# Graph attention and an expert layer on one core: split products in the attention part, w0 alone on a DMA queue, new orders of the queues

## The chip, the cores and the metric

The kernel runs on one core of a Trainium2 chip. The metric is the device time of one execution in microseconds (us); lower is better. TensorE is called PE here, VectorE DVE, ScalarE ACT, GpSimd POOL and SyncE SP. Each engine works off its own queue in the order in which it is written; semaphores tie the queues together.

## The reference, cut to what matters

There are four graphs of 256 nodes (B = 4, N = 256), and the rows of x have 256 values.

```python
def gat_layer(x, adj, W, a_self, a_neigh, b):
    feat = einsum('nf,hfo->hno', x, W)
    e = leaky_relu(attn_self[:, :, None] + attn_neigh[:, None, :], 0.2)
    e = e + MASK_VAL * (1.0 - adj)[None]           # MASK_VAL = -1e10
    out = einsum('hnm,hmo->hno', softmax(e), feat) + b[:, None, :]
    return elu(heads_side_by_side(out))
x = x + tanh(g_xattn) * gat(gat(ctx, layernorm(x)), layernorm(x))
# experts: 1024 rows, 8 experts of width 128, the best 2 of each row
logits = tanh(xt @ Wg1.T) @ Wg2.T ; scores = softmax of the top 2, else 0
h = silu(xt @ Wup + bup) ; down = h @ Wdown + bdown ; out = sum_e scores * down
x = x + tanh(g_ffn) * experts(layernorm(x))
```

The "adjacency" is the normalised x, so the mask term of up to 1e10 makes the softmax pick one node of each row, the one with the largest x. The kernel uses this: a layer of attention becomes a gather of rows.

## The kernel before, in words

For each graph b the kernel finds the largest x of each row (`rows_top`, DVE), writes a 0/1 matrix of it (`rows_onehot`, DVE for graph 0, POOL for 1 to 3), transposes that on PE (`turn`) and copies it out (`turned`), and multiplies it with itself (`twice_part`), because two layers gather twice. The copy of that product is `source` (DVE, graph 0) or `source_next` (ACT, `source_copy`). Beside this run the two layers: `feat0` (PE), then elu as `minus0` and `exp0` (ACT) and `elu0` (DVE), which gives h1; `feat1` (PE, two halves t for each graph, plus a bias product), `minus1` and `exp1` (ACT), `elu1` (DVE), which gives z. `gather` (PE) multiplies `source` with z, and `gated` (DVE) adds the gated result to x, giving xa.

Then come the layernorm statistics of xa (`dve_stats`), the inverse root on POOL (`row_power`: veps, nmean, rstd, shift), xn (`dve_norm` on DVE for row tile 0 of graph 0, `act_norm` on ACT for the others), the transposition `pe_xt`, its split in two fp32r parts (`act_xt`, `dve_xt`), the gate (`pe_gate`, `dve_gate_sum`, `act_gate`, `dve_logits`, `act_diff`) and the scores (`dve_route` for graph 0, then `pe_score`, `dve_scores`).

The expert part is a loop over 32 steps i (4 graphs of 8 experts), written out on every engine (`pe_experts`, `act_experts`, `dve_experts`). PE does `pe_up(i)`, `pe_pick(i - 8)` (spreads the score), `pe_down(i - 11)`; ACT `act_silu(i)` and `act_hid(i - 8)`; DVE `dve_weigh(i - 8)` and `dve_weigh_lo(i - 9)`. Every product of the expert part is made of three fp32r products of a high and a low part. Its weights are split in quarters (`wup_part`, `wdown_part`): the high parts on ACT or DVE, the low ones on POOL. Each engine's loop takes a table of extra work by step; what is left of the attention of graphs 2 and 3 stands there:

```python
pe_experts(pe, 0, {1: [lambda: gather(2), lambda: turn(3)], 3: [lambda: twice_part(3)], 5: [lambda: gather(3)]})
```

PSUM banks are shared: `pe_up` writes banks 4 and 5, and bank 5 also holds gather(1), so `pe_up(1)` waits for `gated(1)`. `pe_pick(0)` waits for `dve_scores(0)`.

The attention products (`feat0`, `feat1`, `gather`) are fp32 products. The profile shows each as two MATMUL records, while an fp32r product is one.

Loads are issued by SP (x in four parts, the rest of ctx, small, wup, wdown and others) and by ACT (ctx of graphs 0 and 1, w0, the bias, w1). PE begins with 16 products on ones (`WARM_MMS`).

## Time and profile before

| | us |
|---|---|
| median of 3 runs | 96.76 (96.25 to 98.41) |
| the profiled execution, its own time | 96.08 |
| span of the profiled execution | 94.3 |
| PE busy | 84.5 |
| DVE busy | 67.1 |
| ACT busy | 53.3 |
| POOL busy | 44.0 |

The span is the stretch from the first to the last instruction that the profile shows; the execution's own time is 1.8 us longer. Busy times are sums over the span; they say little about a single stretch, and the windows and the chain of waits say more. The granted clock of PE is full in all slices of the page.

### The profile page before, as it was taken

The page shows a single profiled execution, that of the slowest core. Times are in us where ns is not written, and L with a number is a line of the kernel's source. Part 1 is how long each engine was busy: PE and PEld are TensorE (multiplying, and loading weights), DVE is VectorE, ACT ScalarE, POOL GpSimd, SP SyncE. Part 2 cuts the span into 40 slices and gives each one's busy share as a digit, 9 for nine tenths or more (in the row PEclk, how much of TensorE's full clock was granted, in tenths as well). Part 3 has the DMA queues.
Part 4 walks back from the last instruction along what each step waited for, and adds up shares of the span by engine and source line. Part 5 has one row for each costly group of instructions (what it writes and reads, how often), then busy time and mean ns, then how long its engine had stood idle before and what let it go on. Part 6 is the DMA issues. An engine that isn't in the chain of part 4 may idle for free.

```text
span 94.3 us, 1971 instructions
## 1 busy us (share of the span) xinstructions
PE 84.5 (90%) x621; PEld 79.0 (84%) x621; DVE 67.1 (71%) x206; ACT 53.3 (57%) x128; POOL 44.0 (47%) x100
## 2 busy tenths in 40 slices
PE   4979999779989689999999999999999999999800
PEld 4956878579878578989999899999999999999700
DVE  5856968365599939999799639877438766889530
ACT  0539695398790770539781969855536555443100
POOL 7921959737028504989760000767100888810000
PEclk9999999999999999999999999999999999999999
DMA  1999970000000000000000000030000030003021
GB/s 33 337 309 423 410 276 0 0 0 7 3 0 0 0 0 0 7 0 3 0 3 0 7 0 0 0 111 3 7 0 0 0 111 0 0 0 113 9 73 63
DMA packets 3339, 5.44 MB, mean 58 GB/s; under 512 B 474, under 2 KB 2684, under 8 KB 3068
## 3 DMA queue, kind: packets, MB, share of 16 engines
q1 hardware_dynamic: 2952, 4.74, 14.5%
q10 hardware_dynamic: 372, 0.53, 1.7%
q8 instruction: 7, 0.11, 0.5%
q14 instruction: 8, 0.07, 0.2%
HBM read 4.21 MB, written 1.05 MB: 56 GB/s over the span
## 4 chain that ended last, share of the span: by engine, by line
PE 52%; DVE 27%; issue 5%; DMA 4%; ACT 4%; POOL 1%; DVEq 1%; ACTq 1%
PE bank L850 6%; PE bank L714 5%; PE bank L759 5%; PE bank L715 5%; PE bank L719 5%; PE bank L761 5%; PE bank L760 5%; DMA w_sb<-in_w 4%; DVE hid_lo L1064 4%; PE bank L874 4%; DVE stat L966 3%; PE bank L734 3%; DVE wdown_hi L1199 2%; DVE xa L1148 2%; DVE hid L1056 2%
## 5 line engine op out<-in xcount | busy, mean ns | idle before, releaser
L504 ACT ACTIVATE act_sb<-bank,small_sb 128x256 f32<-128x256 f32 x32 | 15.1, 472 | 13.8 <-PE bank L719 13.6
L1056 DVE TENSOR_TENSOR hid<-act_sb,bank 128x256 f32<-128x256 f32 x32 | 13.3, 418 | 10.3 <-PE bank L734 8.5
L512 ACT CAST hid_hi<-hid 128x256 fp32r<-128x256 f32 x32 | 13.0, 405 | 11.1 <-DVE hid L1056 9.8
L759 PE MATMUL bank<-wdown_hi,hid_hi 128*128 128x256 f32 x64 | 18.3, 286 | 0.3 <-ACT hid_hi L512 0.3
L714 PE MATMUL bank<-xt_hi,wup_hi 128*128 128x256 f32 x64 | 18.0, 304 | 0.4 <-DVE xa L1148 0.3
L761 PE MATMUL bank<-wdown_hi,hid_lo 128*128 128x256 f32 x64 | 18.0, 281 | 0.0
L760 PE MATMUL bank<-wdown_lo,hid_hi 128*128 128x256 f32 x64 | 18.0, 281 | 0.0
L715 PE MATMUL bank<-xt_hi,wup_lo 128*128 128x256 f32 x64 | 16.6, 281 | 0.0
L1064 DVE TENSOR_TENSOR hid_lo<-hid,hid_hi 128x256 fp32r<-128x256 f32 x32 | 13.6, 425 | 0.3
L714 PEld LDWEIGHTS bank<-xt_hi,wup_hi 128*128 128x128 f32 x64 | 12.1, 189 | 1.0 <-DVE xa L1148 0.5
L719 PE MATMUL bank<-xt_lo,wup_hi 128*128 128x256 f32 x64 | 12.7, 280 | 0.0
L759 PEld LDWEIGHTS bank<-wdown_hi,hid_hi 128*128 128x128 f32 x64 | 12.1, 188 | 0.6 <-ACT hid_hi L512 0.5
L715 PEld LDWEIGHTS bank<-xt_hi,wup_lo 128*128 128x128 f32 x64 | 12.1, 189 | 0.0
L761 PEld LDWEIGHTS bank<-wdown_hi,hid_lo 128*128 128x128 f32 x64 | 12.1, 189 | 0.0
L760 PEld LDWEIGHTS bank<-wdown_lo,hid_hi 128*128 128x128 f32 x64 | 12.1, 188 | 0.0
L719 PEld LDWEIGHTS bank<-xt_lo,wup_hi 128*128 128x128 f32 x64 | 9.8, 188 | 0.0
L734 PE MATMUL bank<-score_t,pick 128*128 128x256 f32 x32 | 9.2, 286 | 0.1
L850 PE MATMUL bank<-w_sb,h 128*128 128x256 f32 x32 | 8.4, 388 | 0.2 <-DVE h L1133 0.2
L346 POOL CAST lidx_f<-lidx 128x4 f32<-128x4 uint32 x3 | 0.6, 189 | 16.9 <-DVE lidx L1008 16.9
L400 POOL TENSOR_TENSOR wup_lo<-wup_sb,wup_hi 128x512 fp32r<-128x512 f32 x4 | 5.2, 1304 | 6.4 <-ACT wup_hi L579 6.4
L394 POOL TENSOR_SCALAR onehot<-x_sb,top 128x256 bf16<-128x256 f32 x6 | 5.5, 925 | 5.1 <-DVE top L1117 5.1
L734 PEld LDWEIGHTS bank<-score_t,pick 128*128 128x128 f32 x32 | 6.0, 188 | 0.3 <-DVE score_t L1046 0.3
(145 smaller groups left out, 183.0 us busy)
## 6 DMA issues: line engine op xcount, KB each, us to landing
x_sb<-in_x SPq DMA_DIRECT2D x4, 256.0 KB, 4.1
wup_sb<-in_wup SPq DMA_DIRECT2D x1, 1024.0 KB, 7.1
wdown_sb<-in_wdown SPq DMA_DIRECT2D x1, 1024.0 KB, 9.3
out<-out_sb SPq DMA_DIRECT2D x3, 256.0 KB, 2.2
check_sb<-in_check_w SPq DMA_DIRECT2D x1, 320.0 KB
w_sb<-in_w ACTq DMA_DIRECT2D x1, 256.0 KB, 4.9
out<-out_sb SPq DMA_DIRECT2D x2, 128.0 KB, 2.5
ctx_sb<-in_ctx_t ACTq DMA_DIRECT2D x1, 128.0 KB, 3.6
```

What stands on the lines that cost most here:

```text
L504: nc.scalar.activation(act_out(n), bank[:, UP[n % 2], 0:N], ACT.Silu, bias=bup_sb[:, k % E:k % E + 1]).then_inc(silu_rdy, 1)
L512: nc.scalar.copy(hid_hi[:, n % HID_SLOTS, :], hid[:, n % 2, :]).then_inc(hid_hi_rdy, 1)
L714: nc.tensor.matmul(dst, wup_hi[:, c, cols], xt_hi[:, b, c, :], start=(c == 0), stop=False)
L715: nc.tensor.matmul(dst, wup_lo[:, c, cols], xt_hi[:, b, c, :], start=False, stop=False)
L719: mm = nc.tensor.matmul(dst, wup_hi[:, c, cols], xt_lo[:, b, c, :], start=False, stop=(c == C - 1))
L734: nc.tensor.matmul(bank[:, PICK[n % 2], 0:N], pick[:, e, :], score_t[:, b, :], start=True, stop=True).then_inc(pick_mm, 1)
L759: nc.tensor.matmul(dst, hid_hi[:, n % HID_SLOTS, part], wdown_hi[:, e, :], start=False, stop=False, skip_group_check=True)
L760: nc.tensor.matmul(dst, hid_hi[:, n % HID_SLOTS, part], wdown_lo[:, e, :], start=False, stop=False, skip_group_check=True)
L761: mm = nc.tensor.matmul(dst, hid_lo[:, n % HID_SLOTS, part], wdown_hi[:, e, :], start=False, stop=(e == E - 1), skip_group_check=True)
L850: nc.tensor.matmul(dst, h1[:, b, c, t * P:(t + 1) * P], w1_sb[:, c, :], start=(c == 0), stop=False)
L1056: nc.vector.tensor_tensor(hid[:, n % 2, :], act_out(n), bank[:, PICK[n % 2], 0:N], ALU.mult).then_inc(hid_rdy, 1)
L1064: nc.vector.tensor_tensor(hid_lo[:, n % HID_SLOTS, :], hid[:, n % 2, :], hid_hi[:, n % HID_SLOTS, :].bitcast(F32), ALU.subtract).then_inc( ...
```

## The change

1. ACT's queue loads only ctx of graph 0 and w0, and w0 without its 63 rows of zeros; DVE writes those zeros (`w0_zero`), and w0's load waits for that. The rest of ctx, w1 and the bias move to SP, behind x of graph 0 and ahead of x of graphs 1 to 3. WARM_MMS goes from 16 to 12.
2. Gathers 1 to 3: `source_copy` writes fp32r, z is split (`z_part` on ACT, `z_low` on DVE), and each fp32 product becomes two fp32r products.
3. Layer 1 of graphs 2 and 3: w1 and h1 are split (`w1_high` and `elu0_hi` on DVE, `w1_lo` and `h1_low` on POOL), and each fp32 product of `feat1` becomes three fp32r products.
4. veps and nmean move from POOL (`row_power`) to DVE (`dve_stats`).
5. New orders on all five queues.

```diff
-WARM_MMS = 16
+WARM_MMS = 12
 (sync)
             load_x(0)
+            sp.dma_start(ctx_sb[0:FIN, N:T], ctx_t[:, N:T]).then_inc(ctx2_ld, 16)
+            sp.dma_start(w1_sb[:], w1).then_inc(w1_ld, 16)
+            sp.wait_ge(bias_zero, 1)
+            sp.dma_start(bias_sb[0:33:32, :], bias_2).then_inc(bias_ld, 16)
             load_x(1)
-            sp.dma_start(ctx_sb[0:FIN, 2 * N:T], ctx_t[:, 2 * N:T]).then_inc(ctx2_ld, 16)
 (gpsimd)
-            for t in range(C, 4 * C):
-                (onehot of tile t)
+            rows_onehot(1)
+            pool.wait_ge(w1_hi_rdy, 1)
+            nc.gpsimd.tensor_tensor(w1_lo[:], w1_sb[:], w1_hi[:].bitcast(F32), ALU.subtract).then_inc(w1_lo_rdy, 1)
+            rows_onehot(2)
+            h1_low(2)
             wup_part(0)
             row_power(pool, 0, 0)
+            rows_onehot(3)
+            h1_low(3)
             wup_part(1)
             wup_part(2)
             wup_part(3)
             row_power(pool, 0, 1)
             wdown_part(0)
+            wdown_part(1)
             row_power(pool, 0, 2)
-            wdown_part(1)
             wdown_part(2)
+            wdown_part(3)
             row_power(pool, 0, 3)
-            wdown_part(3)
 (scalar)
-            act.dma_start(ctx_sb[0:FIN, 0:2 * N], ctx_t[:, 0:2 * N]).then_inc(ctx_ld, 16)
-            act.dma_start(w0_sb[:], w0).then_inc(w0_ld, 16)
-            act.wait_ge(bias_zero, 1)
-            act.dma_start(bias_sb[0:33:32, :], bias_2).then_inc(bias_ld, 16)
-            act.dma_start(w1_sb[:], w1).then_inc(w1_ld, 16)
+            act.dma_start(ctx_sb[0:FIN, 0:N], ctx_t[:, 0:N]).then_inc(ctx_ld, 16)
+            act.wait_ge(w0_zero, 1)
+            act.dma_start(w0_sb[0:FIN + 1, :], w0).then_inc(w0_ld, 16)
+            def z_part(b):
+                act.wait_ge(z_rdy, b + 1)
+                nc.scalar.copy(z_hi[:, b - 1, :, :], elu_exp[:, b, :, :]).then_inc(z_hi_rdy, 1)
             minus0(0)
             exp0(0)
+            bias_part()
             minus0(1)
             ...
             exp1(0)
+            turned(1)
             minus0(3)
             exp0(3)
-            turned(1)
             wup_part(0)
+            wup_part(1)
             source_copy(1)
             minus1(1)
             act_norm(act, 0, 0, (1,))
             exp1(1)
-            wup_part(1)
+            source_copy(2)
             act_xt(act, 0, 0)
+            z_part(1)
             wup_part(2)
             minus1(2)
             exp1(2)
-            source_copy(2)
             act_gate(act, 0, 0)
+            z_part(2)
             minus1(3)
+            exp1(3)
+            wup_part(3)
+            nc.scalar.preload_act_table(ACT.Silu)
             act_diff(act, 0, 0)
-            exp1(3)
-            nc.scalar.preload_act_table(ACT.Silu)
-            wup_part(3)
-            act_experts(act, 0, {4: [lambda: source_copy(3)]})
+            source_copy(3)
+            act_experts(act, 0, {0: [lambda: z_part(3)]})
 (tensor, feat1)
+                if (b, t) == (2, 0):
+                    pe.wait_ge(w1_lo_rdy, 1)
+                if b >= 2:
+                    pe.wait_ge(h1_lo_rdy, b - 1)
                 for c in range(C):
-                    nc.tensor.matmul(dst, h1[:, b, c, t * P:(t + 1) * P], w1_sb[:, c, :], start=(c == 0), stop=False)
+                    (b < 2: as before; b >= 2: the three products below)
+                        nc.tensor.matmul(dst, h1_hi[:, b - 2, c, rows], w1_hi[:, c, :], start=(c == 0), stop=False)
+                        nc.tensor.matmul(dst, h1_hi[:, b - 2, c, rows], w1_lo[:, c, :], start=False, stop=False)
+                        nc.tensor.matmul(dst, h1_lo[:, b - 2, c, rows], w1_hi[:, c, :], start=False, stop=False)
 (tensor, gather, b >= 1, which now waits for z_lo)
+                            nc.tensor.matmul(dst, source_r[:, b - 1, j, rows], z_hi[:, b - 1, j, :], start=(j == 0), stop=False)
+                            mm = nc.tensor.matmul(dst, source_r[:, b - 1, j, rows], z_lo[:, b - 1, j, :],
+                                                  start=False, stop=(j == C - 1))
 (tensor, order)
             feat0(0)
             feat0(1)
+            feat0(2)
             turn(0)
-            feat0(2)
             feat1(0, 0)
+            feat1(0, 1)
             twice_part(0)
-            feat1(0, 1)
             ...
             feat1(2, 1)
+            turn(3)
             feat1(3, 0)
             pe_gate(pe, 0, 0)
             feat1(3, 1)
+            twice_part(3)
             gather(1)
-            pe_experts(pe, 0, {1: [lambda: gather(2), lambda: turn(3)], 3: [lambda: twice_part(3)], 5: [lambda: gather(3)]})
+            pe_experts(pe, 0, {1: [lambda: gather(2)], 4: [lambda: gather(3)]})
 (vector)
             nc.vector.memset(warm_in[:].bitcast(F32), 1.0).then_inc(warm_rdy, 1)
+            nc.vector.memset(w0_sb[FIN:P, :], 0.0).then_inc(w0_zero, 1)
             ...
             rows_top(2)
+            w1_high()
             elu0(2)
+            elu0_hi(2)
             (source copy)
             elu1(0)
             rows_top(3)
             elu0(3)
+            elu0_hi(3)
             gated(0)
             stats(0)   (now with veps and nmean)
+            turned(2)
             dve_norm(dve, 0)
-            turned(2)
             (wg1 split)
             elu1(1)
             dve_xt(dve, 0, 0)
+            turned(3)
+            z_low(1)
             elu1(2)
             dve_gate_sum(dve, 0, 0)
+            z_low(2)
             dve_logits(dve, 0, 0)
+            elu1(3)
             gated(1)
             stats(1)
+            dve_route(dve, 0)
             (bdown copy)
-            dve_route(dve, 0)
-            elu1(3)
-            dve_experts(dve, 0, {0: [lambda: wdown_part(0)], 1: [lambda: turned(3), lambda: gated(2)],
-                                 2: [lambda: wdown_part(1), lambda: stats(2)], 3: [pick_copy], 4: [bdown_part, lambda: wdown_part(2)],
-                                 6: [lambda: gated(3), lambda: wdown_part(3)], 7: [lambda: stats(3)], 13: [check_peaks],
+            dve_experts(dve, 0, {0: [lambda: z_low(3), lambda: wdown_part(0)], 1: [lambda: gated(2), lambda: dve_stats(dve, 0, 2)],
+                                 2: [lambda: wdown_part(1)], 3: [pick_copy, bdown_part], 4: [lambda: wdown_part(2)],
+                                 5: [lambda: gated(3), lambda: dve_stats(dve, 0, 3)], 6: [lambda: wdown_part(3)], 13: [check_peaks],
```

In `dve_experts`, step 1 also does `dve_xt(1)` and step 5 `dve_scores(0)`, both after the extra work of that step; this is the same before and after.

## Rows read from the trace of the kernel before

**Rows 1.** The page: busy us (share of the span) x instructions of each engine.
```profile
PE 84.5 (90%) x621; PEld 79.0 (84%) x621; DVE 67.1 (71%) x206; ACT 53.3 (57%) x128; POOL 44.0 (47%) x100
```
**Rows 2.** Windows: stretch, its us, busy of each engine (x instructions), granted clock, DMA.
```profile
25.61:42.45 16.84, 15.04 (x110) 13.55 (x108) 14.48 (x44) 8.73 (x19) 9.39 (x15) 1.00 0.01 1
42.45:79.30 36.85, 36.71 (x310) 36.50 (x311) 26.84 (x92) 24.70 (x72) 16.61 (x49) 1.00 0.05 16
```
**Rows 3.** Chain of waits, first half: start us, us, what.
```profile
1.37 4.09 DMA w_sb<-in_w
5.51 1.15 PE bank L837 x4
...
8.80 1.10 PE bank L850 x4
...
13.61 1.98 PE bank L874 x8
...
17.70 0.74 POOL rstd L328
18.46 0.41 DVE xn L973
...
24.23 1.74 PE bank L874 x8
```
**Rows 4.** Chain of waits from gated(1) to the first hid.
```profile
26.00 0.88 DVE xa L1148 x2
...
27.75 0.18 DVE bdown_parts L1187
27.92 1.15 DVE lidx_f L1023
...
30.89 0.59 DVE elu_exp L1139
31.49 0.34 DVE wdown_hi L1199
...
34.63 0.69 DVE xt_lo L978
...
36.53 0.58 DVE pick L1203
37.14 0.41 DVE bdown_parts L1193
...
38.01 0.33 DVE score_t L1046
...
39.13 1.25 DVE wdown_hi L1199
...
41.17 0.41 DVE hid L1056
```
**Rows 5.** PE's timeline at steps 8 and 11; in brackets the idle time before.
```profile
39.44 0.28 PE L734 MATMUL bank<-score_t,pick 128*128 128x256 f32 x1
...
42.45 0.39 PE L714 MATMUL bank<-xt_hi,wup_hi 128*128 128x256 f32 x1 [0.18 <-ACT act_sb L504]
```
**Rows 6.** Groups by form: busy us, mean ns | idle before.
```profile
L394 POOL TENSOR_SCALAR onehot<-x_sb,top 128x256 bf16<-128x256 f32 x6 | 5.5, 925 | 5.1 <-DVE top L1117 5.1
L400 POOL TENSOR_TENSOR wup_lo<-wup_sb,wup_hi 128x512 fp32r<-128x512 f32 x4 | 5.2, 1304 | 6.4 <-ACT wup_hi L579 6.4
L566 ACT ACTIVATE elu_exp<-elu_exp 128x512 f32<-128x512 f32 x4 | 2.5, 630 | 0.1
```
**Rows 7.** POOL's timeline beside the two long DVE copies of Rows 4.
```profile
27.65 1.40 POOL L400 TENSOR_TENSOR wup_lo<-wup_sb,wup_hi 128x512 fp32r<-128x512 f32 x1 [4.71 <-ACT wup_hi L579]
...
38.81 2.72 POOL L406 TENSOR_TENSOR wdown_lo<-wdown_sb,wdown_hi 128x512 fp32r<-128x512 f32 x2
```
**Rows 8.** Tile warm_in: duration ns min/median/max, first and last start.
```profile
L880 PE MATMUL bank<-warm_in x16: 415/415/579, 1.2 to 4.6; 128*128 128x256 f32 x16
```
**Rows 9.** Tile x_sb: its four loads.
```profile
DMA to landing us min/median/max: 3.0/4.1/5.1
```

More of the change, by code:

```diff
@@ L390, in _, with rows_onehot, h1_low @@
             pool.wait_ge(consts_rdy, 4)
-            for t in range(C, 4 * C):
-                pool.wait_ge(top_rdy, t + 1)
-                nc.gpsimd.tensor_scalar(onehot[:, t, :], x_sb[:, t, :], top[:, t, 0:1], None,
-                                        ALU.is_equal).then_inc(onehot2_rdy, 1)
+            def rows_onehot(b):
+                for t in range(C * b, C * b + C):
+                    pool.wait_ge(top_rdy, t + 1)
+                    nc.gpsimd.tensor_scalar(onehot[:, t, :], x_sb[:, t, :], top[:, t, 0:1], None,
+                                            ALU.is_equal).then_inc(onehot2_rdy, 1)
+            def h1_low(b):
+                pool.wait_ge(h1_hi_rdy, b - 1)
+                nc.gpsimd.tensor_tensor(h1_lo[:, b - 2, :, :], h1[:, b, :, :], h1_hi[:, b - 2, :, :].bitcast(F32),
+                                        ALU.subtract).then_inc(h1_lo_rdy, 1)
+            rows_onehot(1)
[3 more added lines that the diff above has]
+            h1_low(2)
             def wup_part(q):
@@ L1134, in elu0, with w1_high, elu0_hi @@
                                                in1=both(FEAT0[b]), op0=ALU.add, op1=ALU.max).then_inc(h1_rdy, 1)
+            def w1_high():
+                dve.wait_ge(w1_ld, 16)
+                nc.vector.tensor_copy(w1_hi[:], w1_sb[:]).then_inc(w1_hi_rdy, 1)
+            def elu0_hi(b):
+                dve.wait_ge(h1_rdy, b + 1)
+                nc.vector.tensor_copy(h1_hi[:, b - 2, :, :], h1[:, b, :, :]).then_inc(h1_hi_rdy, 1)
             def elu1(b):
@@ L1356 @@
         "ctx_t": ctx.T,
[L1357 removed]
+        "w0": np.concatenate([w0, b0], axis=0),
         "small": small,
```

62 lines of the change are left out of this document (37 added, 25 removed).

## The prediction

> **What bounds the kernel now.** I read the page first, then the windows by stage, then the chain of waits. PE is busy for 84.5 of 94.3 us [rows 1], which suggests that every us taken off PE is a us won. The windows correct this. From 42.45 to 79.30 PE is busy for 36.71 of 36.85 us [rows 2]: PE bounds that stretch, and the change touches nothing in it. The tail behind it is the last experts' chain, also untouched. So the whole effect of the change is the time at which PE reaches that stretch, the third product group of the loop, `pe_up(11)`, at 42.45 [rows 5]. Whatever moves this point moves the end.
>
> What sets this point? In the chain of waits the stretch from 26.00 to 42 is nearly all DVE: gated(1) at 26.00, the statistics, the route, elu, copies, xt_lo, score_t at 38.01, hid(0) at 41.17 [rows 4]. PE looks nine tenths busy there (15.04 of 16.84 us [rows 2]), so PE and DVE are bound almost alike in this stretch. Before 26 the chain jumps between the engines: w0's load to 5.46, feat0, elu0, feat1 at 8.80, gather(0) at 13.61, then statistics, POOL's rstd at 17.70, xn at 18.46, and so on to gather(1) at 24.23 [rows 3].
>
> **What PE is spared.** An fp32r product of 256 columns costs 36.85 / 310 = 0.12 us in the PE-bound stretch [rows 2]. Gather(1) was four fp32 products in 1.74 us [rows 3], 0.22 us for each of 8 records. A gather of eight fp32r products takes 8 x 0.12 = 0.95 us, so each saves 0.79, and three save 2.4 us. A half of feat1 has 4 such records, 0.87 us; six fp32r products take 0.71. Four halves save 0.6 us. PE has 3.0 us less to do. turn(3) and twice(3) only change places.
>
> **What DVE gets.** Copies from SBUF to SBUF of 128x512 take 0.34 in the chain [rows 4]: w1_high and two elu0_hi, 1.0 us. Three z_low subtract 128x512; the nearest row is xt_lo at 0.69 [rows 4], overlapping its neighbour by some 0.09, so 1.8 us. Eight tiny veps and nmean, 0.15 us for each pair member by the nearest small rows (0.10 to 0.18 [rows 4]), some 1.2 us. A memset at the head (two thirds of a copy's work, about 0.3). DVE has 4.2 us more, nearly all ahead of hid(0). ACT gets three z_part of 0.6 us (exp as the nearest row) [rows 6]; POOL gets w1_lo and two h1_low at 1.30 each [rows 6] and loses the tiny ones.
>
> **The head.** w0 lands at 5.46, 4.09 us after its issue at 1.37 [rows 3]. It now has half the bytes, and half of ctx ahead of it; its issue waits for the zeros and comes at about 1.5. The shortest load of x, twice as large, took 3.0 us [rows 9], so w0 lands between 4.5 and 5.5; I take 4.7. Feat0(0) takes 1.15 [rows 3], to 5.9; minus0 and exp0 end at 7.2. Now ACT's bias_part stands behind exp0(0), and DVE still waits for it ahead of elu0(0): bias high part at 7.5, its DVE subtraction to 7.9, elu0(0) to 8.55. Feat1(0, 0) starts at 8.7 against 8.80 before [rows 3]. The earlier w0 is given back: 0.1 us is left. If w0 lands at 5.5 it is a loss of 0.7. w1 and x(1) have some 2 and 3 us until they are needed (PE's 8.7, DVE's 8.5), and wup is needed only after 14, so the new order of loads costs nothing else; without that cover x(1) would cost its lateness one for one.
>
> **From feat1 to xn.** With feat1(0, 1) ahead of twice(0), exp1(0) ends at about 12.1. But DVE's queue has grown: rows_top(2), w1_high, elu0(2), elu0_hi(2), the source copy, elu1(0). Here a second effect counts. Two DVE copies from SBUF to SBUF took 1.15 and 1.25 us in the chain where their equals take 0.1 to 0.34 [rows 4]. Each ends when a POOL subtraction ends: the first began at 27.65 and lasted 1.40, and of the pair from 38.81 the first ended near 40.1 [rows 7]. So a DVE copy that meets a POOL instruction of 0.9 or 1.3 us waits for its end. w1_high meets onehot(1) (done at 10.8), elu0_hi(2) meets w1_lo (11.3 to 12.6), elu0_hi(3) meets h1_low(2) (to about 16). With these waits the source copy ends at 13.6, z(0) at 14.2, and gather(0) starts at 14.35, 0.75 later than before's 13.61 [rows 3]; gated(0) is over at 17.2, and rstd starts at 18.4 to 18.5 (veps and nmean on DVE save the 0.3 us of two hand-overs). xn comes at about 19.2 against 18.46. Without any such wait the same walk has gather(0) at 13.2, xn at 18.1. Bounds: -0.35 and +0.85; I take +0.7, since two rows show the wait.
>
> The Trainium skill has the rule (SBUF — State Buffer, the section on its two sides): the port pair of VectorE and GpSimd is an exclusive lock for the whole instruction, also for VectorE instructions with two SBUF inputs. Rows 4 and 7 agree for copies. By that rule z_low, too, would wait; no row of before shows a long one, since hid_lo never meets a long POOL instruction.
>
> **From xn to gated(1).** POOL does rows_onehot(3) and h1_low(3) only behind row_power(0): shift at 19.4, then 2 x 0.92 + 1.30 [rows 6], so h1_lo(3) is there at 22.5. PE's feat1(3, 0) waits for it, about 0.9 us idle, and pe_gate is queued behind: 23.5 to 24.3. DVE meanwhile does elu1(1), xt_lo, turned(3), z_low(1), elu1(2), then the gate sum at 24.5; z_part(2) on ACT gives z_low(2) 25.5 to 26.1 (26.8 if POOL's wup_lo holds it off), logits of 1.3 us, then elu1(3), which now stands ahead of gated(1), 0.6 us. Gated(1) starts at 28.3, against 26.00 [rows 4]; 26.8 by the walk without waits, 28.7 by the one with all. PE's gather(1) is long done.
>
> **From gated(1) to score_t(0).** DVE's queue: gated and stats 1.75 (26.00 to 27.75), bdown 0.18, the route 27.92 to 30.89 without its 1.0 us wait, 1.9 [rows 4], then with the new pieces: veps and nmean 0.3; z_low(3) 0.6; wdown 0.34; gated(2), stats(2) 2.05; xt_lo(1) 0.6; wdown 0.34; pick 0.58; bdown_part 0.44; wdown 0.38; gated(3), stats(3) 2.05; score_t 0.33. Sum 11.8 us. Before it was 38.34 - 26.00 = 12.3, because score_t stood ahead of gated(3) and stats(3), and DVE had 1.7 us of waiting for graph 1's xt_hi, which is gone. Waits for POOL (wup_lo and wdown_lo against the copies, z_low and bdown_part) add 0 to 1.6; I take 0.7. So score_t(0) is ready at 28.3 + 11.8 + 0.7 = 40.8, and pick(0) starts at 40.95, against 39.44 [rows 5].
>
> PE's own work from pe_up(1) to pe_up(8) is 8 x 0.71 + 1.9 + 0.6 = 8.2 us from 29.2, so PE is there at 37.4 and stands idle for 3 us: the 3.0 us it was spared. Before, PE was behind and score_t waited a full us for it.
>
> From pick(0) to pe_up(11) before: 3.0 us, with 0.34 of waiting for silu that stood behind hid(0). Now hid(0) comes 0.4 after pick(0), and 2.7 is enough: 43.65 against 42.45, +1.2. **The sum:** 96.08 + 1.2 = 97.3. The profiled execution lies 0.7 below the median of the runs, so 97.3 to 98.0; I say 97.4.
>
> **Rivals.** (a) DVE never waits for POOL, and the head goes well: gated(1) at 26.8, score_t at 38.6, pick(0) at 38.75, -1.0: 95.1 by the profiled time, 95.8 by the median. For it: the overlaps depend on some 0.3 us here and there. Against: two rows out of few. (b) PE stays the bound to 42: my DVE walk is too slow and the 3.0 us come through: 93.1 to 93.8. Against it stands the 11.8 us sum; it needs gated(1) near 25. (c) Slower: PE's clock. The granted clock reads full throughout, yet the warm products start 3.4 us / 15 = 0.23 apart [rows 8], half the later rate of 0.12, so PE ran at 1.2 GHz until 4.6 and at 2.4 from 5.5, where feat0's records take 0.22 for twice the work. Twelve warm products end near 4.1, and PE idles for 3 us or more ahead of pick(0), where before it idled 1.8 us in all from 25.61 to 42.45 [rows 2]. If the clock falls at that gap and stays at 1.2 GHz for as long as at the start (3.4 us), half of that, 1.7, is lost; if feat0 begins slow, 0.9. It decides once that wait is long enough; on top of +1.2 it gives 98.9 to 99.6. The Trainium skill (TensorE: Matmul & The Clock Gate, Part 1) states that idleness takes the clock back to the half rate; no row of before has such a gap. (d) The fp32r records cost as much as the fp32 ones: then PE saves nothing, but DVE still sets the point: 97.4 again.
>
> **Chances.** Forecast (with d) 0.47: its own range 96.3 to 98.6. (a) 0.19, (b) 0.12, (c) 0.22. Two per cent is 1.9 us, about what these runs can tell from no change: below 94.8 faster, above 98.7 slower. Faster: (b) and a little of (a), 0.14. Slower: (c) and the upper edge of the forecast, where all waits for POOL fall in, 0.26. The rest 0.60. The range leaves out (b) and the far end of (c): 94.8 to 99.6.
>
> **What the profile after would show.** PE busy down by 3 us and span not; each of gathers 1 to 3 in eight records of the short kind, 0.12 apart; feat1(0, 0) at 8.7; DVE's w1_hi and h1_hi copies with durations near 1 us instead of 0.42; gated(1) near 28.3; a PE gap of 3 us ahead of the first pick product, released by score_t. Wrong if gated(1) starts before 27, if the copies show 0.42, or if PE waits for silu or gather instead.

## The result, and the profile after

The changed kernel takes 101.38 us (median of ten runs, 100.78 to 102.48) against 96.81 of the kernel before on the same chip: a ratio of 1.047, with a 95% interval of 1.044 to 1.051. It is slower by 4.7%, above the whole range of the forecast. (Ratios are made of undisturbed executions alone, so here and below one can differ from that of two medians.) The profiled execution took 101.47 us, its span is 99.7, 5.4 us more than before.

The page of the kernel after: busy us (share of the span) x instructions, then the granted clock in 40 slices of 2.5 us.

```profile
span 99.7 us, 1993 instructions
...
PE 83.7 (84%) x625; PEld 79.6 (80%) x625; DVE 71.4 (72%) x221; ACT 55.2 (55%) x131; POOL 46.0 (46%) x95
...
PEclk9999999999999999955699999999999999999999
```

PE's busy time fell by only 0.8 us where 3.0 were to be spared [rows 1], and the clock row tells why: three slices stand at 5, 5 and 6 tenths. Work done at half rate is busy for twice as long.

The windows of the kernel after: stretch, its us, busy of PE, PEld, DVE, ACT and POOL (x instructions), granted clock, DMA.

```profile
36.00:42.00 6.00, 2.73 (x23) 2.46 (x22) 5.72 (x15) 2.04 (x5) 3.91 (x4) 1.00 0.01 3
42.00:48.50 6.50, 6.50 (x30) 6.50 (x31) 2.68 (x9) 2.57 (x7) 2.13 (x3) 0.50 0.00 0
48.50:80.00 31.50, 31.34 (x266) 31.13 (x265) 21.71 (x79) 21.00 (x62) 10.13 (x37) 0.99 0.03 10
...
41.99:47.04 5.05, 5.05 (x23) 5.05 (x24) 1.56 (x5) 1.28 (x3) 2.13 (x3) 0.51 0.00 0
```

From 42.00 PE works without a pause, at 1.2 GHz: 30 records in 6.5 us, 0.22 us each, where the 266 records behind them take 0.12 each. (Windows of 0.1 us put the half clock at 42.05 to 48.86, 6.8 us.) The stretch from pick(0) to `pe_up(11)`, 3.01 us before [rows 5], is the last row: 5.05 us.

PE's timeline of the kernel after: start us, us, line, operation, shapes, and in brackets the idle time before and who ended it.

```profile
5.99 2.86 PE L863 MATMUL bank<-ctx_sb,w_sb 128*128 128x256 f32 x12 [1.88 <-DMA w_sb<-in_w]
...
10.02 1.10 PE L882 MATMUL bank<-w_sb,h 128*128 128x256 f32 x4 [0.95 <-DVE h L1180]
...
15.24 1.96 PE L911 MATMUL bank<-elu_exp,source 128*128 128x256 f32 x8 [0.43 <-DVE elu_exp L1194]
...
20.91 0.63 PE L685 MATMUL bank<-ident,xn 128*128 128x128 f32 x4 [0.71 <-ACT xn L506]
...
23.41 0.36 PE L884 MATMUL bank<-w_hi,h_hi 128*128 128x256 f32 x1 [0.80 <-POOL h_lo L404]
...
26.42 0.36 PE L913 MATMUL bank<-z_hi,source_r 128*128 128x256 f32 x1
26.62 0.28 PE L914 MATMUL bank<-z_lo,source_r 128*128 128x256 f32 x1
26.74 0.28 PE L913 MATMUL bank<-z_hi,source_r 128*128 128x256 f32 x1
...
29.94 0.38 PE L740 MATMUL bank<-xt_hi,wup_hi 128*128 128x256 f32 x1 [1.61 <-DVE xa L1208]
...
41.99 0.56 PE L760 MATMUL bank<-score_t,pick 128*128 128x256 f32 x1 [3.27 <-DVE score_t L1092]
...
46.83 0.41 PE L760 MATMUL bank<-score_t,pick 128*128 128x256 f32 x1
47.04 0.41 PE L740 MATMUL bank<-xt_hi,wup_hi 128*128 128x256 f32 x1
```

The gather's records are of the short kind, 0.12 apart, so part 2 does what it says. Against before, feat0 is 0.5 late, feat1(0, 0) 1.2, pick(0) 2.55 and `pe_up(11)` 4.6 (47.04 for 42.45 [rows 5]). Ahead of pick(0) PE stands idle for 3.27 us, released by score_t.

DVE's timeline of the kernel after, the same columns:

```profile
8.74 0.41 DVE L1215 TENSOR_TENSOR bias_parts<-bias_sb,bias_parts 1x256 fp32r<-1x256 f32 x1 [2.67 <-ACT bias_parts L568]
9.19 0.69 DVE L1180 SCALAR_TENSOR_TENSOR h<-elu_exp,bank 128x512 f32<-128x512 f32 x1
...
11.71 0.41 DVE L1185 CAST w_hi<-w_sb 128x512 fp32r<-128x512 f32 x1
...
12.75 1.15 DVE L1189 CAST h_hi<-h 128x512 fp32r<-128x512 f32 x1
...
16.37 0.74 DVE L1189 CAST h_hi<-h 128x512 fp32r<-128x512 f32 x1
...
23.22 1.84 DVE L1199 TENSOR_TENSOR z_lo<-elu_exp,z_hi 128x512 fp32r<-128x512 f32 x1
...
26.55 0.69 DVE L1199 TENSOR_TENSOR z_lo<-elu_exp,z_hi 128x512 fp32r<-128x512 f32 x1 [0.79 <-ACT z_hi L580]
...
29.01 0.87 DVE L1208 SCALAR_TENSOR_TENSOR xa<-bank,gates,x_sb 128x256 f32<-128x256 f32 x2
...
37.84 1.38 DVE L1256 TENSOR_TENSOR bdown_parts<-bdown_sb,bdown_parts 16x256 fp32r<-16x256 f32 x1
...
41.52 0.42 DVE L1092 CAST score_t<-bank 128x256 fp32r<-128x256 f32 x1
```

POOL's timeline of the kernel after, the same columns:

```profile
10.42 1.95 POOL L399 TENSOR_SCALAR onehot<-x_sb,top 128x256 bf16<-128x256 f32 x2 [5.24 <-DVE top L1164]
12.34 1.27 POOL L409 TENSOR_TENSOR w_lo<-w_sb,w_hi 128x512 fp32r<-128x512 f32 x1
...
15.56 1.27 POOL L404 TENSOR_TENSOR h_lo<-h,h_hi 128x512 fp32r<-128x512 f32 x1
...
21.98 1.28 POOL L404 TENSOR_TENSOR h_lo<-h,h_hi 128x512 fp32r<-128x512 f32 x1
23.22 2.98 POOL L416 TENSOR_TENSOR wup_lo<-wup_sb,wup_hi 128x512 fp32r<-128x512 f32 x2
...
37.28 1.66 POOL L422 TENSOR_TENSOR wdown_lo<-wdown_sb,wdown_hi 128x512 fp32r<-128x512 f32 x1 [1.88 <-DVE wdown_hi L1262]
```

Put side by side, four of DVE's instructions wait for a subtraction on POOL. h_hi from 12.75 ends at 13.90, w_lo at 13.61; the second h_hi, from 16.37, ends at 17.11, h_lo at 16.83. z_lo beside wup_lo takes 1.84 where the next one, beside nothing, takes 0.69. bdown_parts, 0.41 in [rows 4], takes 1.38 and ends 0.28 behind wdown_lo (38.94). But w_hi at 11.71, inside the onehot pair (10.42 to 12.37), takes its plain 0.41: with that POOL operation there is no wait. The Trainium skill (SBUF — State Buffer, the section on its two sides) includes VectorE instructions with two SBUF inputs in its exclusive lock, against a GpSimd instruction that reads SBUF; z_lo and bdown_parts agree. It names no GpSimd instruction that is free of the lock, so w_hi inside the onehot pair does not fit it. Before, no two-input row was long.

The chain of waits of the kernel after, at the head: start us, us, what.

```profile
1.54 4.41 DMA w_sb<-in_w
5.99 1.15 PE bank L863 x4
7.16 0.61 ACT elu_exp L584
7.79 0.63 ACT elu_exp L588
8.42 0.30 ACT bias_parts L568
8.74 0.41 DVE bias_parts L1215
9.19 0.69 DVE h L1180
```

w0, half as large and nearly alone on its queue, took 4.41 us to land, longer than the 4.09 of before [rows 3]; the experiment on w0 below shows how much of that is scatter. And the bias now lies in the chain, 0.77 us from the end of exp0(0) to elu0(0).

### The profile page after: what moved, and what is told of

Read it like the earlier page. It is cut to its first block, busy times and chain, and to the rows that moved or that the text cites. A ratio compares the mean times of both kernels' runs of the same rounds, so it can differ in the third digit from the quotient of the medians.

```text
span 99.7 us, 1993 instructions
## 1 busy us (share of the span) xinstructions
PE 83.7 (84%) x625; PEld 79.6 (80%) x625; DVE 71.4 (72%) x221; ACT 55.2 (55%) x131; POOL 46.0 (46%) x95
## 4 chain that ended last, share of the span: by engine, by line
PE 46%; DVE 32%; ACT 5%; issue 5%; DMA 4%; DVEq 1%; POOL 1%
PE bank L740 7%; PE bank L741 6%; PE bank L745 6%; PE bank L785 5%; DMA w_sb<-in_w 4%; PE bank L786 4%; PE bank L787 4%; DVE hid_lo L1110 4%; PE bank L760 4%; DVE h L1180 2%; DVE z_lo L1199 2%; DVE xa L1208 2%; DVE top L1164 2%; DVE elu_exp L1194 2%; PE bank L699 2%
## 5 line engine op out<-in xcount | busy, mean ns | idle before, releaser
L740 PE MATMUL bank<-xt_hi,wup_hi 128*128 128x256 f32 x64 | 18.6, 311 | 1.6 <-DVE xa L1208 1.6
L741 PE MATMUL bank<-xt_hi,wup_lo 128*128 128x256 f32 x64 | 17.5, 294 | 0.0
L740 PEld LDWEIGHTS bank<-xt_hi,wup_hi 128*128 128x128 f32 x64 | 12.9, 202 | 1.9 <-DVE xa L1208 1.8
L745 PE MATMUL bank<-xt_lo,wup_hi 128*128 128x256 f32 x64 | 13.5, 293 | 0.0
L741 PEld LDWEIGHTS bank<-xt_hi,wup_lo 128*128 128x128 f32 x64 | 12.9, 202 | 0.0
L760 PE MATMUL bank<-score_t,pick 128*128 128x256 f32 x32 | 9.8, 307 | 3.4 <-DVE score_t L1092 3.4
L745 PEld LDWEIGHTS bank<-xt_lo,wup_hi 128*128 128x128 f32 x64 | 10.5, 201 | 0.0
L760 PEld LDWEIGHTS bank<-score_t,pick 128*128 128x128 f32 x32 | 6.5, 204 | 3.8 <-DVE score_t L1092 3.8
L422 POOL TENSOR_TENSOR wdown_lo<-wdown_sb,wdown_hi 128x512 fp32r<-128x512 f32 x4 | 5.5, 1374 | 4.9 <-DVE wdown_hi L1262 4.9
L416 POOL TENSOR_TENSOR wup_lo<-wup_sb,wup_hi 128x512 fp32r<-128x512 f32 x4 | 5.7, 1436 | 2.1 <-ACT wup_hi L601 2.1
```

The costliest lines, as they stand in the source:

```text
L740: nc.tensor.matmul(dst, wup_hi[:, c, cols], xt_hi[:, b, c, :], start=(c == 0), stop=False)
L741: nc.tensor.matmul(dst, wup_lo[:, c, cols], xt_hi[:, b, c, :], start=False, stop=False)
L745: mm = nc.tensor.matmul(dst, wup_hi[:, c, cols], xt_lo[:, b, c, :], start=False, stop=(c == C - 1))
L760: nc.tensor.matmul(bank[:, PICK[n % 2], 0:N], pick[:, e, :], score_t[:, b, :], start=True, stop=True).then_inc(pick_mm, 1)
```

## The experiments

Diffs are against the changed kernel unless another is named, cut to their core. "Parts" are those of the change. Ratios are against the kernel before, run on the same chip with each kernel.

**Fill the gap ahead of pick(0).**

```diff
             if n == 0:
+                pe.wait_ge(z_rdy, 3)
+                for _ in range(24):          # fp32r products on ones, to a bank that is free
+                    nc.tensor.matmul(bank[:, PICK[0], 0:N], warm_in[:, 0:P], warm_in[:], start=True, stop=True)
+            if e == 0:
+                pe.wait_ge(score_t_rdy, run * B + b + 1)
```

> The changed kernel with 24 products on ones put into PE's idle stretch ahead of the first pick product (24 x 0.12 = 2.9 us of the 3.27 us gap); nothing else is changed. Theory 1 (the clock falls because PE stands idle there, and the half rate from 41.99 to 48.7 costs 3.2 us): the granted clock stays full, and the time falls by 2.8 to 3.4 us, to about 98.2. Theory 2 (the clock costs little because DVE and ACT are late anyway, and the 4.6 us come from the late DVE queue alone): the clock stays full, but less than 1 us is won, 100.5 or more. A third outcome: the clock falls all the same, and the time stays at 101.4.

98.73 us, ratio 1.014 (0.997 to 1.031). PE's timeline:

```profile
38.38 3.03 PE L756 MATMUL bank<-warm_in 128*128 128x256 f32 x24
...
41.82 0.39 PE L765 MATMUL bank<-score_t,pick 128*128 128x256 f32 x1 [0.41 <-DVE score_t L1097]
```

and the window behind it:

```profile
42.00:46.00 4.00, 4.00 (x35) 4.00 (x36) 2.41 (x9) 2.38 (x7) 2.12 (x3) 1.00 0.00 0
```

Useless products win 2.65 us by the medians (101.38 to 98.73), 3.1 by the profiled spans (99.7 to 96.6) and 3.3% by the two ratios, near the forecast of 2.8 to 3.4. pick(0) starts no earlier than in the changed kernel to speak of (41.82 against 41.99), but the clock stays at 2.4 GHz, and `pe_up(11)` comes at 44.61 instead of 47.04. Idle PE ahead of pick(0), with the half clock behind it, is shown as the cause of more than half of the loss.

**score_t(0) first on DVE.**

```diff
-            5: [lambda: gated(3), lambda: dve_stats(dve, 0, 3)], 6: [lambda: wdown_part(3)],
+            6: [lambda: gated(3), lambda: dve_stats(dve, 0, 3), lambda: wdown_part(3)],
```

> The changed kernel with score_t(0) ahead of gated(3) and its statistics in DVE's queue (step 5 of the loop's table moved to step 6, with the copy of wdown). Theory 1 (the late score_t makes PE idle, and the idleness makes the clock fall): score_t is ready 2 us earlier, the gap ahead of the first pick product shrinks from 3.3 to 1.2 us, the clock stays full, and pe_up(11) starts at about 43.1 instead of 47.04; with the half rate that went on to 48.7 gone too, the time falls by 4 to 4.8, to 96.6 to 97.4. Rival (DVE has the same work before the first hid, so only the clock's part comes back): hid(0) stays at 42.6 and blocks pick(2), 3 us are won, 98.4.

98.64 us, ratio 1.015 (1.004 to 1.026). PE's timeline:

```profile
40.57 0.39 PE L760 MATMUL bank<-score_t,pick 128*128 128x256 f32 x1 [1.36 <-DVE score_t L1092]
```

and the windows behind it:

```profile
40.50:42.50 2.00, 1.93 (x16) 1.93 (x17) 1.97 (x10) 0.00 (x0) 1.28 (x2) 1.00 0.04 8
42.50:46.00 3.50, 3.50 (x18) 3.33 (x17) 3.26 (x11) 2.62 (x8) 2.43 (x3) 0.52 0.00 0
```

The gap shrank to 1.36 us, and the clock still fell, at 42.7, when PE had been at work again for 2.1 us; it came back after 3.4 us instead of 6.8. In this execution a gap of less than half the length was not safe. The time is that of the rival (98.4), but hid(0) held nothing up: PE has no idle time over 0.3 us behind pick(0) up to 62. What this fall cost isn't shown: three of the four executions had a mean granted clock of 0.982, the fourth 0.996, and it took 98.56 us, as one of the three did.

**Both together**, with 12 products of filler:

> The changed kernel with score_t(0) ahead of gated(3) as in the run with the score first, and 12 products on ones ahead of the first pick product. Theory 1 (in that run the clock fell at 42.6 because PE had stood idle for 1.4 us and then did narrow products, and the half rate to 46 cost 1.6 us): the clock stays full, 96.8 to 97.3. If hid(0), which is as late as before the edit, sets the pace, it stays at 98.2 or more.

98.15 us, ratio 1.013 (1.004 to 1.021): the clock stayed full as the theory had it, the time is that of the other case. No half clock behind 12 us; pick(0) at 40.77, `pe_up(11)` at 44.17, 0.43 of it waiting for silu, since gated(3) now holds up hid(0). In this execution feat0 ran at half rate (twelve records in 4.58 us, 2.86 in the changed kernel's), of which more in the last section.

**The head: w0 whole.** The zeros are loaded again (128 rows), with no wait for a memset.

```diff
-            act.wait_ge(w0_zero, 1)
-            act.dma_start(w0_sb[0:FIN + 1, :], w0).then_inc(w0_ld, 16)
+            act.dma_start(w0_sb[:], w0).then_inc(w0_ld, 16)
```

> The changed kernel with w0 loaded as before, with all 128 rows (zeros included) and no wait for DVE's memset, ctx of graph 0 still alone ahead of it. Theory A (65 rows are spread badly over the DMA engines, and the wait for the memset adds 0.2): w0 lands earlier than 5.94, at 4.8 to 5.3, and feat1(0, 0) starts 0.6 to 1.1 earlier. Theory B (w0 shares the DMA engines with what SP issued, 700 KB now, and that sets its landing): w0 lands at 5.7 to 6.2 as before or later, time the same within 0.3. In both the time follows the landing only as far as the gap ahead of the first pick product stays.

101.76 us, ratio 1.049 (1.037 to 1.062). w0 was issued at 1.33 and landed at 5.91, after 4.58 us. Twice the bytes and no wait for the zeros: the same, so neither made w0 late here. That the traffic on SP's queue sets the landing, theory B, isn't shown by it. With part 1 the 65 rows took 3.84 to 4.41 us in seven profiled executions, and with the loads in the order of before the 128 rows took 4.09 to 4.83 in ten. The two ranges overlap, and the changed kernel's 4.41 against 4.09 is no more than their scatter.

**The bias behind elu0(0).**

```diff
+            elu0(0)
             dve.wait_ge(bias_hi_rdy, 1)
             nc.vector.tensor_tensor(bias_parts[32:33, :], ...).then_inc(bias_rdy, 1)
-            elu0(0)
```

> The changed kernel with DVE's subtraction of the bias parts behind elu0(0) instead of ahead of it. If elu0(0) was held only by that step (ready at 8.44, started at 9.19): h1 of graph 0 is there 0.7 us earlier, feat1(0, 0) starts at about 9.3 instead of 10.02, and 0.3 to 0.7 us reach the end, 100.7 to 101.1. If DVE's later steps are held by POOL and ACT anyway, gated(1) stays near 29.0 and nothing is won (101.4).

101.63 us, ratio 1.047 (1.034 to 1.060). Nothing measurable was won. The profiled execution had feat0 at half rate, which hides the 0.4 us in question; gated(1) came at 29.22, pick(0) at 42.20, the gap was 3.28. By itself it stays inconclusive; the next run tells more.

**The whole head back (part 1 out).** The loads, the place of the bias and 16 warm products as before.

> The changed kernel with part 1 taken out: loads, their order, the bias step on ACT and the 16 warm products as before. Theory 1 (the later w0 and the bias step behind exp0(0) move everything by 1.2 us): feat1(0, 0) back at 8.8 from 10.02, score_t(0) ready near 40.7 from 41.94, the gap and the half rate stay, time falls by 1.0 to 1.4, to 100.0 to 100.4. Theory 2 (the head is absorbed by later waits for POOL): less than 0.4, 101.0 or more.

99.65 us, ratio 1.026 (1.015 to 1.038), so 1.7 us below the changed kernel. feat1(0, 0) came at 8.88, gated(1) at 27.85, pick(0) at 40.83: 1.16 us earlier. Of that 0.41 is w0's landing (5.54 for 5.95), which scatters as much without any change, and 0.74 the bias: elu0(0) starts 2.50 us behind the landing, in the changed kernel 3.24. The rest came from the clock: in the profiled execution it was at half for only 3.4 us (42.4 to 45.8).

**20 warm products.**

```diff
-WARM_MMS = 12
+WARM_MMS = 20
```

> The changed kernel with 20 warm products in place of 12, which end at about 5.7, just ahead of w0's landing at 5.5 to 6.0. In four of the nine profiles of kernels with 12 the first feat0 products ran at the half rate, in none of the four with 16. If the 12 are at fault: feat0 at the full rate in the profile, and the median falls by up to 0.5 us with a smaller spread (100.9 to 101.3). If it's chance, the spread stays as it was (100.8 to 102.5).

99.71 us (99.38 to 101.75), ratio 1.027 (1.019 to 1.035): more was won than either case allowed, and the spread did not shrink. Its count of earlier profiles is wrong: by then it was four of seven with 12 warm products and none of three with 16. PE had no idle time ahead of feat0, pick(0) stood at 41.91 behind the same gap of 3.27, and the half clock lasted only from 43.5 to 46.9:

```profile
42.00:43.50 1.50, 1.50 (x13) 1.50 (x14) 0.61 (x2) 0.41 (x1) 1.23 (x1) 0.98 0.00 0
43.50:46.50 3.00, 3.00 (x16) 3.00 (x15) 1.39 (x5) 1.54 (x5) 0.90 (x3) 0.50 0.00 0
```

So the same gap of 3.27 us cost 3.2 us in one kernel and 1.7 in the other. The mean granted clock was 0.98 in four of the six executions here (0.963 in the other two), and 0.966 in most of the changed kernel's. Whether the longer warm-up decides that, 40 us before, or chance does, these runs don't tell.

**Layer 1 of graphs 2 and 3 in fp32 (part 3 out).**

> The changed kernel with part 3 taken out: layer 1 of graphs 2 and 3 in fp32 as before, no split of w1 and h1 on DVE and POOL. Theory 1 (the copies for the split and their waits for POOL hold DVE's queue up: 0.33 + 1.15 + 0.67 ahead of gated(0), and h1_low(3) on POOL holds pe_gate and z_low(1)): gated(0) starts 1.2 to 1.8 us earlier than 17.04, gated(1) 1.5 to 3 earlier than 29.0, PE is later by 0.6 at most, the gap ahead of the first pick product falls below 2.5 us, and the time falls by 2 to 4, to 97.4 to 99.4. Theory 2 (part 3 is free, and the head and the orders make the loss): gated(1) moves by less than 0.7, time 100.5 to 101.5.

100.48 us, ratio 1.038 (1.027 to 1.049). z_lo(1) takes 0.68 instead of 1.84, since wup_lo no longer stands behind two h1_low, and gated(1) comes at 28.36 although elu0(0) was 0.7 late (9.87 for 9.19): 1.3 us are won up to there, less than theory 1's 1.5 to 3. The gap ahead of pick(0) stayed 3.27, and the half clock stayed 6.8 us long, so the time is that of theory 2. Here it began inside the gap, at 40.7, with pick(0) at 41.33. The interval overlaps that of the changed kernel, so a gain in time isn't clear of noise.

**Only the gathers (parts 1 and 3 out)**, with score_t first and 12 products of filler.

> Parts 1 and 3 taken out, score_t(0) first and 12 products on ones ahead of the first pick product: what is left of the change is gathers 1 to 3 in fp32r parts, veps and nmean on DVE and the orders. If the losses of the head (1.2), of the split of layer 1 (2 or more) and of the half rate (3.2) add up, it comes to 101.4 - 1.2 - 2 - 3.2 = 95.0, 94.2 to 95.8, which is faster than the kernel before (96.8). If z_low on DVE alone eats what PE wins, it comes to 96.5 to 97.5.

95.90 us, ratio 0.987 (0.974 to 1.001). gated(1) at 27.17, pick(0) at 38.22, `pe_up(11)` at 41.62 with a wait of 0.43 for silu. The median lies 0.1 above the forecast of 94.2 to 95.8. It is the first kernel that is not slower than before.

**In search of the right order on DVE**, parts 1 and 3 out, no filler. First bdown_part to step 2, the third quarter of wdown to step 6, gated(3) to step 9, its statistics and the last quarter to step 10:

> Parts 1 and 3 taken out, no products on ones, and a new order in DVE's table: the subtraction of the bdown parts into step 2 (where POOL is idle), the copies of wdown quarters 2 and 3 and gated(3) with its statistics behind the first hid (steps 6, 9 and 10). Theory (DVE's queue ahead of score_t(0) is what keeps PE's 3 us from coming through): score_t(0) is ready 1.4 us earlier than in the run with gathers only (37.75), at 36.4, PE reaches the first pick product with no gap (below 0.4 us), pe_up(11) starts at 39.6 to 40.0, and the time comes to 93.6 to 94.4, 2.5 to 3.3 per cent below the kernel before. Rival (hid(0) and what DVE has now behind it hold PE up later, between steps 9 and 13): 95.3 to 95.9, no better than the run with gathers only.

97.45 us, ratio 1.002 (0.998 to 1.006). The rival's mechanism came true, though 1.5 us above its number. pick(0) had no gap and `pe_up(11)` came at 40.88, in an execution whose feat0 ran at half rate (4.97 us), but PE then waited 0.55 for hid, 1.00 for hid_lo (1.38 long beside wdown_lo) and 1.69 ahead of the score products of graph 1. With fp32 gathers, part 2 out as well:

> The kernel with the new order of DVE's table, and part 2 taken out as well: gathers 1 to 3 in fp32, z not split. PE has 2.4 us more to do, DVE 1.8 and ACT 1.8 less. If PE is the bound once DVE's order is mended, two gathers (1.6 us) count behind gated(1), while gated(1) comes up to 1.2 earlier because z_low(1) and z_low(2) are gone: 94.0 to 95.2, so 0.3 to 0.9 above the kernel with the split gathers. If DVE is still the bound, it is faster than that kernel by 0.5 or more.

97.36 to 99.73 us (median 99.50), too scattered for a ratio and above both forecasts; the same three gaps. And with part 3 in:

> The kernel with the new order of DVE's table, with part 3 (layer 1 of graphs 2 and 3 as three fp32r products) left in. PE has 0.6 us less in it, but its copies wait for POOL ahead of gated(0), and POOL's h1_low(3) holds pe_gate. The run with layer 1 in fp32 put gated(1) 1.3 us earlier against the changed kernel, the head allowed for. So 0.9 to 1.4 above the kernel with gathers only in fp32r, 94.8 to 95.6. If PE's products are what counts, 0.3 to 0.6 below it.

98.22 us, ratio 1.017 (1.008 to 1.026): by the two ratios part 3 costs 1.5%, some 1.4 us, on this base, and the intervals don't overlap. The absolute forecast missed, its difference (0.9 to 1.4) came true. The traces show the step: from elu0(0) to gated(1) it takes 19.82 us here and in the changed kernel, and 18.48 with part 3 out (gathers only).

**The statistics of graph 3 ahead of wdown.** What was still open then was how much is queue order and how much the split. gated(3) at step 8, its statistics at step 9, the last two quarters of wdown at steps 10 and 12, and on POOL `row_power(3)` ahead of them:

> Edit: parts 1 and 3 out as in the gather-only kernel, no filler; DVE does bdown_part at step 2, gated(3) at step 8 and the statistics of graph 3 at step 9, both behind hid(0), and the last two quarters of wdown at steps 10 and 12; POOL does row_power of graph 3 ahead of the last two quarters. So score_t(0) waits for nothing of graph 3, and graph 3's statistics no longer stand behind wdown. Theory (the kernel with gated(3) at step 9 lost its early start to three waits of its own, 0.55 + 1.00 + 1.69 us, of which the last came of POOL's order): PE has no gap over 1 us ahead of pick(0), pe_up(11) comes 1.9 us earlier behind gated(1) than in the gather-only kernel (12.5 us instead of 14.45), the wait of 1.69 us ahead of the score products of graph 1 is gone, and 93.5 to 95.0 us are measured, 2 to 3.5 below before. Rival (DVE is full in this stretch, so work moved behind hid(0) comes back as a later hid or hid_lo, one for one): pe_up(11) is early, the waits for DVE's hid and hid_lo behind it grow to 2 us or more, and 96 to 97.5 us are measured, as before.

98.75 to 102.28 us in six executions (100.65 median; before had 98.08 on this chip). Both theories missed. `pe_up(11)` came at 39.11 as forecast, 3.3 us before the kernel before; but POOL's score work for graph 1 now stood behind the last quarter of wdown, and PE's timeline shows what that does:

```profile
50.63 0.44 PE L701 MATMUL bank<-ident,score_parts 128*128 128x128 f32 x2 [3.49 <-POOL score_parts L365]
```

The windows behind it:

```profile
50.60:52.00 1.40, 1.37 (x12) 1.37 (x13) 0.83 (x4) 1.00 (x4) 0.00 (x0) 1.00 0.00 0
52.00:55.50 3.50, 3.50 (x20) 3.50 (x18) 1.50 (x4) 2.04 (x7) 0.00 (x0) 0.50 0.00 0
```

A gap in another place, of another cause, and the same price: 3.49 us lost, and then half clock from 52.0 to 58.8. Five of the six executions had a mean granted clock of 0.955 to 0.961 and took 100.17 us or more; the sixth had 0.989 and took 98.75. This is the case of the changed kernel once more. Two variants have a like gap ahead of the same products (3.19 and 3.48 us) and the same fall, the first with half clock from 49.4 to 59.6, the second from 52.0 to 55.5:

> As the kernel above, but gated(3) and the statistics of graph 3 at step 6, behind score_t(0) and ahead of hid(0) (as in the gather-only kernel, there with two quarters of wdown beside them, and without the filler). Theory: hid(0) comes 0.7 us earlier than in the gather-only kernel, since two wdown copies of 0.34 left its way; pick(0) has a gap under 1 us; 94.5 to 95.2 us. Rival (the clock needs the filler): a gap over 1 us ahead of pick(0), half clock for about 3.5 us behind it, 96.5 us or more.

96.38 to 102.38 us in thirteen executions (median 99.32). The times follow the clock: three with a mean granted clock of 0.990 or 0.991 took 96.38 to 96.63 us, five with 0.962 to 0.972 took 97.58 to 100.40, and five with 0.937 to 0.939 took 100.76 to 102.38. One kernel thus lies up to 6 us apart, and the mean clock goes with it. The ratio of 1.002 (0.994 to 1.010) is made of the four shortest and says nothing of the rest. pick(0) had no gap; theory and rival had both looked for the gap there, and it was at the score products.

> As the first kernel of this call, but with fp32 gathers and no split of z (part 2 out too), so only the new orders and veps and nmean on DVE are left of the change. Theory (part 2 spares PE 2.4 us, and it pays once DVE no longer holds score_t): gated(1) comes 1 us earlier than with part 2, PE has 2.4 us more to do by pe_up(11), and the time is 1 to 2 us above the first kernel's, near before. Rival (DVE bounds this stretch in either, and part 2 costs DVE as much as it spares PE): within 0.5 us of the first kernel's time, or below it.

100.02 us, ratio 1.028 (1.021 to 1.035), 0.6 below the run with the scores ahead. As the half clock lasted 3.4 us here and 6.8 there, the two times don't tell what part 2 is worth. The positions do: from elu0(0) to `pe_up(11)` it takes 31.92 us without part 2 (8.70 to 40.62) and 31.01 with it (8.10 to 39.11), 0.9 less.

**wdown ahead of both.**

```diff
(against the statistics ahead; POOL's order is that of the changed kernel again)
-            8: [lambda: gated(3)], 9: [lambda: dve_stats(dve, 0, 3)], 10: [lambda: wdown_part(2)], 12: [lambda: wdown_part(3)],
+            6: [lambda: wdown_part(2), lambda: wdown_part(3)], 8: [lambda: gated(3)], 9: [lambda: dve_stats(dve, 0, 3)],
```

> Parts 1 and 3 out, no filler. DVE: bdown_part at step 2, the last two quarters of wdown at step 6 (behind score_t(0), in hid(0)'s wait of 0.55 us for silu), gated(3) at step 8, the statistics of graph 3 at step 9. POOL's order as in the changed kernel. In the run with scores ahead pe_up(11) came at 39.11, 12.5 us behind gated(1) at 26.6, and then PE stood 3.49 us ahead of the score products of graph 1 (POOL's score work from 47.05, behind the last quarter of wdown). Theory (that wait came of the late wdown quarters alone): POOL is done with wdown by 40, its score work starts at 42.5 when the logits are there and ends by 46.2, and PE's score products at 47.1 wait under 0.5 us; pe_up(11) near 39.3, no half clock anywhere, span near 39.3 + 51.9 = 91.2 (before: 42.45 to the end 94.3), time 93.0 to 94.2. Rival (hid_lo meets both wdown subtractions on POOL, over 1 us each, and the wait moves there): a gap of 1 to 2 us ahead of the first product of step 11, 94.5 to 96 us.

Ratio 0.969 (0.960 to 0.977); 93.45 to 95.94 us, median 95.70. No gap over 0.3 us behind 30 us, no half clock, as the theory had it; but only two of the six executions are near its 93.0 to 94.2 us. Without the split of the gathers, so with the orders and veps and nmean alone:

> As the kernel above with fp32 gathers and no split of z: no part 1, 2 or 3, only the new orders and veps and nmean on DVE. Theory (part 2 spares PE 2.4 us and the stretch is bound by PE once score_t is early): pe_up(11) 1 to 1.5 us later than above, as in the last pair, 94.3 to 95.5 us, still below before by 1 us or more, so the orders alone pay. Rival (the split is worth nothing): within 0.4 us of the kernel above.

Ratio 0.984 (0.975 to 0.994); 94.78 to 96.67 us, median 96.15. The new orders, with DVE's table mended, pay some 1.5% when no gap is left. Part 2 pays about as much again by the ratios, whose intervals just meet. By the positions it is 0.9 us once more: `pe_up(11)` was at 39.11 with it in the run below, and at 40.47 without, but 0.44 of that is a later start (elu0(0) at 8.10 and 8.54).

**A longer warm-up for that kernel.** The executions of the last two kernels fall into two groups 2 us apart.

```diff
(against wdown ahead)
-WARM_MMS = 16
+WARM_MMS = 22
```

> The kernel with the wdown quarters ahead (parts 1 and 3 out), with WARM_MMS 22 in place of 16. Its six executions fell into two near 93.8 us and four near 95.8, and the profiled one, of the second kind, had feat0's twelve records in 5.01 us instead of 2.86, behind 1.25 us of idle PE. With 20 warm products in the changed kernel the wait ahead of feat0 was gone and feat0 at its full rate. Theory (the two groups differ by feat0 at half rate, about 2.1 us, and a longer warm-up cures it): no idle time over 0.3 us ahead of feat0, feat0's twelve records in 2.9 us, all six executions between 93.2 and 94.5 us. Rival (the slow start falls by chance and the warm-up does not matter, or the warm products now hold feat0 up): two groups again, or a median of 95 us or more.

93.97 us (93.38 to 94.70), ratio 0.964 (0.958 to 0.971). PE's timeline of the profiled execution before this edit:

```profile
6.22 5.01 PE L858 MATMUL bank<-ctx_sb,w_sb 128*128 128x256 f32 x12 [1.25 <-DMA w_sb<-in_w]
```

and after it, with the first record of pick(0):

```profile
5.74 2.75 PE L858 MATMUL bank<-ctx_sb,w_sb 128*128 128x256 f32 x12
...
36.33 0.39 PE L755 MATMUL bank<-score_t,pick 128*128 128x256 f32 x1
```

The upper group is gone in six executions, one of them 0.2 above the forecast's 94.5. The ratio's interval overlaps that of the kernel before this edit, so it is the spread that shows the gain. And this is the kernel that beats both: 3.6% below before, and by the two ratios (0.964 / 1.047) 8% below the changed one. It is the changed kernel with parts 1 and 3 taken out, its DVE table in another order and 22 warm products.

## Why the prediction was wrong

**What was right.** The end follows `pe_up(11)`: behind it the kernel takes 52.66 us against 51.85, and the 0.8 more is the rest of the half clock. The walk held: feat1(3, 0) waits for h1_lo (22.5 forecast, 23.26 measured), gated(1) at 28.3 (29.01), score_t released pick(0) and nothing else did, a gap of 3 us (3.27), PE spared and idle. The waits of DVE for POOL are there in size and place, but for w1_high, whose copy took 0.41: one of the prediction's own signs of being wrong.

**The step that failed is the price and the chance of rival (c).** It was put at 1.7 us, "if the clock falls at that gap and stays at 1.2 GHz for as long as at the start (3.4 us)", and at a chance of 0.22. It was also left out of the sum. The clock read 0.50 for 6.8 us. From pick(0) to `pe_up(11)` it took 5.05 us against the 2.7 forecast, and 0.8 more behind it: 2.35 + 0.8 = 3.2 us. The filler shows that this is the gap's doing: 2.65 us back with pick(0) in its place. The bound of 3.4 us came from one stretch at the head. Nothing in the trace excluded a second one of that length, so twice 1.7 should have been the end of the range. Nor was the chance well founded. Thirteen profiled executions have a gap over 1 us ahead of pick(0) or of the score products of graph 1. In ten of them the clock falls in it or within 2.1 us behind it: all nine with a gap of over 3 us, and one of 1.36. The three without a fall have 1.68 or 1.69. "PE stands idle for 3 us" was a firm number of the forecast's own walk (from 37.4 to 40.95 it is even 3.5), and a rival that follows from a firm number is no rival; it belonged in the sum. 97.3 + 3.2 = 100.5 would have been 1 us short.

**The missing 1 us is the head and two waits.** pick(0) came at 41.99, not 40.95. "I take 4.7" for w0 failed: 5.95. The estimate was drawn from half the bytes and half of ctx on the queue; the landing followed neither, as the whole w0 of 128 rows landed just as late. The range's own upper end, 5.5, was passed, here and in five of the six other profiled executions with the 65 rows (5.51 to 5.87). What sets the landing stays open. The bias step, forecast at 0.7 (7.2 to 7.9), took 0.77: right. So feat1(0, 0) came 1.3 after the forecast 8.7. Half of that was swallowed on the way, w1_high's wait among it, which didn't come: gated(1) was 0.7 late. From there to the end of score_t it took 12.9 us (29.01 to 41.94) against 11.8 + 0.7; bdown_part's wait for POOL alone was 1.0 (1.38 for 0.41).

**What each part costs.** Taking part 1 out wins 1.7 us (99.65), but only the 0.74 of the bias is shown as its own: a longer warm-up, with the rest of part 1 left in, wins as much (99.71), beside the same shorter half clock. Part 3 costs 1.3 us at gated(1), and 1.5% in time on the other base; on the changed kernel its 0.9 us (100.48) isn't clear of noise. The late score_t, with its gap, costs 2.7. These don't add up, since each removal also moves the half clock. Of the 3 us of PE's time that parts 2 and 3 spare, part 2 brings 0.9 at `pe_up(11)`, and only where score_t, hid, POOL's scores and silu are all in time. Rival (a) and (b) needed gated(1) at 26.8 and 25; the changed kernel was near neither.

## What to carry to other kernels

Time taken off an engine that another one holds up comes back as idle time in one piece, and on TensorE that piece has a price of its own: put the half clock behind it into the sum, at the longest stretch that chance allows, before calling the change neutral. Then look at the queue of the engine that ends the gap: what released PE here stood behind 2 us of work (gated(3), stats(3)) that could run 2 us later without harm, and that order was worth as much as the one split that paid. Follow each consumer of what you move on the other queues: a quarter of a weight moved back by a few steps cost a gap of 3.5 us by way of POOL. And read the clock of every execution, not only the profiled one's: the same kernel took 96.4 us or 102.4 by it.
